# Down-projection biases of a mixture-of-experts layer: one matmul of rounded operands over 72 stacked rows in place of an f32 matmul over 8

### What does this kernel compute?

```python
xn = _layernorm(x)                                        # x: 16 x 256 x 128
x = x + attention(xn) + ffn(xn)

def ffn(x):                                               # 4096 tokens, E = 8, I = 256, D = 128
    logits = x @ router_weight.T + router_bias
    topk_logits, topk_idx = jax.lax.top_k(logits, 4)
    combine = zeros(N, E) with softmax(topk_logits) at topk_idx
    gate, up = split(einsum('nd,ejd->nej', x, gate_up_proj) + gate_up_proj_bias)
    gate, up = minimum(gate, 7.0), clip(up, -7.0, 7.0)
    act = (up + 1.0) * gate * sigmoid(1.702 * gate)
    out = einsum('nei,edi->ned', act, down_proj) + down_proj_bias
    return einsum('ned,ne->nd', out, combine)             # bias part: combine @ down_proj_bias
```

### What was edited?

The bias of the downs becomes one matmul of rounded operands (F32R) over a stack of 72 rows. Rows 0 to 7 hold rounded biases and rounded weights, rows 32 to 39 the remainders of the biases against rounded weights, rows 64 to 71 rounded biases against the remainders of the weights; the rows between are zero. VectorE writes the combine weights three times into a tile of 96 columns, TensorE transposes 72 of them, and ScalarE copies 72 rows twice, once in f32 with a scale per row and once rounded. GpSimd subtracts in each pass for the weights' remainders, and once for the biases' remainders; it clears the stacks at the start. The biases are loaded three times, and earlier than before.

```diff
+STACK = 64 + EXPERTS
-        dn_bias = sb("dn_bias", [EXPERTS, P])
+        dn_bias_raw = sb("dn_bias_raw", [STACK, P])
+        dn_bias = sb("dn_bias", [STACK, P], F32R)
+        comb_scale = sb("comb_scale", [STACK, 1])
-        neg_max = sb("neg_max", [HEADS, T])
+        stage = sb("stage", [STACK, T])
+        neg_max = stage[0:HEADS, :]
-        combine = sb("combine", [P, TILES, EXPERTS])
-        comb_t = sb("comb_t", [EXPERTS, T])
-        comb_scaled = neg_max[0:EXPERTS, :]
+        combine = sb("combine", [P, TILES, 96])
+        comb_t = sb("comb_t", [STACK, T], F32R)
+        comb_scaled = stage[0:EXPERTS, :]
...
             load_gu(1)
+            sp.wait_ge(stack_zero, 1)
+            for r in range(0, STACK, 32):
+                load("dn_bias", dn_bias_raw[r:r + EXPERTS, :], ins["dn_bias"])
...
             load("dn", dn_t[:], ins["dn_t"])
-            load("late_w", dn_bias[:], ins["dn_bias"])
...
-                    mm = nc.tensor.transpose(M1.ps[0:EXPERTS, q * P:q * P + P], combine[:, q, :], ident[:])
+                    mm = nc.tensor.transpose(M1.ps[0:STACK, q * P:q * P + P], combine[:, q, 0:STACK], ident[:])
...
                     pr.fill(Y)
+                    pe.wait_ge(comb_split, split_n.step())
                     nc.tensor.matmul(Y.ps[:], dn_bias[:], comb_t[:], start=True, stop=False)
...
-                nc.scalar.mul(comb_scaled, M1.ps[0:EXPERTS, :], 1.0 / ALPHA)
-                nc.scalar.copy(comb_t[:], M1.ps[0:EXPERTS, :]).then_inc(M1.free, 1)
+                nc.scalar.activation(stage[:], M1.ps[0:STACK, :], ACT.Copy, scale=comb_scale[:, 0:1])
+                nc.scalar.copy(comb_t[:], M1.ps[0:STACK, :]).then_inc(M1.free, 1)
...
-                nc.vector.tensor_tensor(combine[:], kept[:].rearrange("p (q e) -> p q e", q=TILES),
-                                        total_inv[:].unsqueeze(2).broadcast_to([P, TILES, EXPERTS]),
+                three = [P, TILES, 3, EXPERTS]
+                nc.vector.tensor_tensor(combine[:].rearrange("p q (s e) -> p q s e", s=3)[:, :, :, 0:EXPERTS],
+                                        kept[:].rearrange("p (q e) -> p q e", q=TILES).unsqueeze(2).broadcast_to(three),
+                                        total_inv[:].unsqueeze(2).unsqueeze(3).broadcast_to(three),
                                         ALU.mult).then_inc(combine_ready, 1)
...
+            def split_combine():
+
+                pool.wait_ge(M1.free, pr.skip(M1))
+                nc.gpsimd.tensor_tensor(comb_t[64:STACK, :], stage[64:STACK, :], comb_t[64:STACK, :].bitcast(F32),
+                                        ALU.subtract).then_inc(comb_split, 1)
+                pool.wait_ge(comb_split, split_n.step())
+
+            def split_dn_bias():
+
+                pool.wait_ge(loaded["dn_bias"], 16 * 3)
+                nc.gpsimd.tensor_copy(dn_bias[:], dn_bias_raw[:]).then_inc(dn_bias_hi, 1)
+                pool.wait_ge(dn_bias_hi, 1)
+                nc.gpsimd.tensor_tensor(dn_bias[32:32 + EXPERTS, :], dn_bias_raw[32:32 + EXPERTS, :],
+                                        dn_bias[32:32 + EXPERTS, :].bitcast(F32), ALU.subtract).then_inc(dn_bias_split, 1)
+                pool.wait_ge(dn_bias_split, 1)
...
             repeat_bias(1)
+            split_dn_bias()
+            split_combine()
             for k in range(FIRST - 1):
                 weigh(k)
...
                     if t + 2 < N:
                         inverse_std()
                     pr.skip(M0, 5)
-                    pr.skip(M1, 4)
+                    pool.wait_ge(rstd_ready, rstd_n.now())
+                    pool.wait_ge(xn_rev_ready, rev_n.now())
+                    split_combine()
+                    pr.skip(M1, 3)
                     for k in range(AHEAD - 1):
                         weigh(k)
```

More of the change, by code:

```diff
@@ L175, in build_layer @@
         BANKS = [GATE, UP, *S, PV, Y, M0, M1]
-        loaded = {n: sem(n + "_loaded") for n in ("attn_w", "first", "router", "ffn_bias", "v_w", "late_w", "dn", "hot", "x", "x_res",
+        loaded = {n: sem(n + "_loaded") for n in ("attn_w", "first", "router", "ffn_bias", "v_w", "late_w", "dn", "dn_bias", "hot", "x", "x_res",
                                                   *(f"gu{c}" for c in range(8)), *(f"bias{g}" for g in range(NG)))}
@@ L188, in build_layer @@
         shifted_ready, exps_ready, combine_ready = sem("shifted_ready"), sem("exps_ready"), sem("combine_ready")
+        stack_zero, dn_bias_hi, dn_bias_split, comb_split = sem("stack_zero"), sem("dn_bias_hi"), sem("dn_bias_split"), sem("comb_split")
         comb_stored, comb_loaded = sem("comb_stored"), [sem("comb_low_loaded"), sem("comb_high_loaded")]
@@ L363, in _ @@
             rows_n, max_n = pr.count(rows_loaded, 16), [pr.count(m, 16) for m in max_loaded]
-            comb_n, weighted_n = pr.count(combine_ready), pr.count(weighted)
+            comb_n, weighted_n, split_n = pr.count(combine_ready), pr.count(weighted), pr.count(comb_split)
             probs_n, rev_n = pr.count(probs_ready), pr.count(xn_rev_ready)
@@ L549, in body @@
                         pe.wait_ge(loaded["dn"], 16)
-                        pe.wait_ge(loaded["late_w"], 16 * 2)
+                        pe.wait_ge(loaded["late_w"], 16)
+                        pe.wait_ge(dn_bias_split, 1)
                     if k >= LAG:
@@ L726, in _ @@
             gate_up(0)
+            act.wait_ge(stack_zero, 3)
             copy_combine()
@@ L957, in _ @@
             invert_total()
+            dve.wait_ge(stack_zero, 4)
             combine_weights()
@@ L1054, in _ @@
             var_n, comb_n = pr.count(var_ready), [pr.count(c, 16) for c in comb_loaded]
-            act_n, free_n = pr.count(act_ready), pr.count(slot_free)
+            act_n, free_n, split_n = pr.count(act_ready), pr.count(slot_free), pr.count(comb_split)
+            rstd_n, rev_n = pr.count(rstd_ready), pr.count(xn_rev_ready)
             def inverse_std():
@@ L1059, in inverse_std @@
                 nc.gpsimd.tensor_tensor(rstd[:], var_eps[:], minus_half[:], ALU.pow).then_inc(rstd_ready, 1)
+                rstd_n.step()
             def split_x():
@@ L1066, in reverse_x @@
                 nc.gpsimd.tensor_copy(xn_rev[:], xn_t[:, ::-1]).then_inc(xn_rev_ready, 1)
+                rev_n.step()
             def split_qk(*banks):
@@ L1092, in _ @@
             nc.gpsimd.memset(minus_half[:], -0.5).then_inc(pool_step, 1)
+            nc.gpsimd.memset(dn_bias_raw[:], 0.0).then_inc(stack_zero, 1)
+            nc.gpsimd.memset(comb_scale[:], 1.0).then_inc(stack_zero, 1)
+            pool.wait_ge(stack_zero, 2)
+            nc.gpsimd.memset(comb_scale[0:EXPERTS, :], 1.0 / ALPHA).then_inc(stack_zero, 1)
+            pool.wait_ge(stack_zero, 3)
+            nc.gpsimd.memset(combine[:], 0.0).then_inc(stack_zero, 1)
             nc.gpsimd.memset(q_rows[:].bitcast(F32), 0.0).then_inc(filled, 1)
@@ L1114, in _ @@
             pr.skip(M0)
-            pr.skip(M1, 2)
+            pr.skip(M1)
             def body(t, last):
```

### What did one profiled run look like?

The page is one execution under the profiler, slowest core; times in us unless marked ns, Lnnn a source line. Parts: engine busy times, 40 slices in busy tenths (PEclk is TensorE's granted clock), DMA queues, the critical chain, the costliest instruction groups (busy, mean ns, idle before and its releaser), DMA issues.

```text
span 601.0 us, 9893 instructions
## 1 busy us (share of the span) xinstructions
PE 542.8 (90%) x3594; PEld 333.6 (56%) x3594; DVE 482.6 (80%) x922; ACT 457.6 (76%) x724; POOL 225.0 (37%) x189
## 2 busy tenths in 40 slices
PE   4879989999899998999989998999989999999994
PEld 3545556565565645655566554656546555575442
DVE  4899886987869886898769978689786988689871
ACT  2867677896788778878778867779778878887772
POOL 5674423532244321554125432254223433154300
PEclk9999999998999999999999999999999999999996
DMA  6950006100251005400071000710025000530000
GB/s 169 304 218 17 4 16 232 53 2 2 59 207 35 3 2 165 136 0 3 2 245 54 1 3 3 244 54 2 2 44 221 19 2 2 161 122 1 4 1 19
DMA packets 27377, 42.56 MB, mean 71 GB/s; under 512 B 2504, under 2 KB 17920, under 8 KB 25152
## 3 DMA queue, kind: packets, MB, share of 16 engines
q1 hardware_dynamic: 27040, 41.77, 21.3%
q10 hardware_dynamic: 288, 0.16, 0.1%
HBM read 26.82 MB, written 2.25 MB: 48 GB/s over the span
## 4 chain that ended last, share of the span: by engine, by line
PE 47%; DVE 33%; issue 9%; ACT 9%; DMA 1%; SPq 1%; POOL 0%; DVEq 0%; ACTq 0%; POOLq 0%
PE y L428 10%; DVE probs L910 10%; PE gate_up L370 6%; PE gate_up L372 5%; PE gate_up L371 5%; DVE row_max L901 5%; DVE u_buf L891 4%; DVE s_buf L896 4%; PE values_misc L474 4%; DVE row_max L902 3%; PE values_misc L444 2%; PE scores L444 2%; ACT scores L632 2%; PE scores L463 2%; PE values_misc L485 2%
## 5 line engine op out<-in xcount | busy, mean ns | idle before, releaser
L1080 POOL TENSOR_TENSOR aw_buf<-s_buf,comb_all 128x512 f32<-128x512 f32 x128 | 168.0, 1313 | 246.5 <-DVE s_buf L896 168.1
L370 PE MATMUL gate_up<-xn_hi,gu_lo 128*128 128x512 f32 x256 | 130.7, 511 | 10.9 <-DVE probs L910 5.9
L428 PE MATMUL y<-aw_buf,dn_t 128*128 128x512 f32 x256 | 137.3, 628 | 0.0
L686 ACT ACTIVATE probs<-probs 128x768 f32<-128x768 f32 x128 | 106.7, 844 | 37.9 <-DVE probs L910 36.6
L896 DVE SCALAR_TENSOR_TENSOR s_buf<-s_buf,u_buf 128x512 f32<-128x512 f32 x128 | 112.1, 875 | 4.3
L662 ACT ACTIVATE s_buf<-gate_up,gate_bias 128x512 f32<-128x512 f32 x128 | 87.6, 684 | 22.6 <-PE gate_up L372 20.7
L372 PE MATMUL gate_up<-xn_hi,gu_hi 128*128 128x512 f32 x256 | 100.9, 394 | 0.0
L371 PE MATMUL gate_up<-xn_lo,gu_hi 128*128 128x512 f32 x256 | 100.4, 392 | 0.0
L668 ACT ACTIVATE u_buf<-gate_up,up_bias 128x512 f32<-128x512 f32 x128 | 87.6, 685 | 2.5 <-PE gate_up L372 2.5
L910 DVE TENSOR_TENSOR probs<-scores,bias 128x768 f32<-128x768 f32 x64 | 60.8, 950 | 33.0 <-PE scores L463 32.9
L891 DVE TENSOR_SCALAR u_buf<-u_buf 128x512 f32<-128x512 f32 x128 | 71.2, 557 | 10.7 <-ACT u_buf L668 10.7
(11 more groups left out here) (116 smaller groups left out, 700.8 us busy)
## 6 DMA issues: line engine op xcount, KB each, us to landing
comb_all<-comb_dram SPq DMA_DIRECT2D x16, 1024.0 KB, 6.9
q_rows<-qk_hi SPq DMA_DIRECT2D x16, 256.0 KB, 6.3
k_rows<-qk_hi SPq DMA_DIRECT2D x16, 256.0 KB, 6.3
x_in<-in_x SPq DMA_DIRECT2D x8, 256.0 KB, 3.3
probs<-in_gu_t SPq DMA_DIRECT2D x8, 256.0 KB, 4.8
bias<-dist_dram SPq DMA_DIRECT2D x4, 512.0 KB, 5.9
q_rows<-qk_lo SPq DMA_DIRECT2D x8, 256.0 KB, 6.4
k_rows<-qk_lo SPq DMA_DIRECT2D x8, 256.0 KB, 6.1
```

What stands on the lines that cost most here:

```text
L370: nc.tensor.matmul(dst, lo, rhs_hi, start=True, stop=False)
L428: nc.tensor.matmul(Y.ps[:], dn_t[:, k, :], aw_buf[:, k % AW_SLOTS, :], start=False, stop=False).then_inc(slot_free, 1)
L686: nc.scalar.activation(p, p, ACT.Exp).then_inc(probs_ready, 1)
L1080: nc.gpsimd.tensor_tensor(aw_buf[:, k % AW_SLOTS, :], s_buf[:, k % SU_SLOTS, :], comb_all[:, k // 2, :], ALU.mult).then_inc(weighted, 1)
```

### How long did it take before?

| what | value |
|---|---|
| median of three runs | 601.15 us (601.1 to 602.31) |
| the profiled execution's own time | 602.85 us |
| its span in the profile | 601.0 us |
| mean granted clock of TensorE | 0.985 of full |
| busy TensorE, VectorE, ScalarE, GpSimd | 90%, 80%, 76%, 37% of the span |
| chain of waits that ended last | TensorE 47%, VectorE 33%, issue 9%, ScalarE 9% |

### What happened to the run time?

The edit cost 0.92% of the run time.

| | before | after |
|---|---|---|
| median of eight runs each | 601.38 us (599.38 to 605.58) | 607.54 us (605.3 to 609.79) |
| ratio after to before | | 1.0092, interval 1.0065 to 1.0119 |
| profiled execution's own time, span | 602.85 us, 601.0 us | 608.91 us, 606.3 us |
| mean granted clock of TensorE in the profile | 0.985 | 0.972 |
| busy TensorE, VectorE, ScalarE, GpSimd | 90%, 80%, 76%, 37% | 90%, 80%, 76%, 39% |

What follows compares the result with a forecast made beforehand. The prediction held that TensorE does not set the time at either changed place; the chain of waits, with VectorE's normalising on it, does. 601.15 + 3.0 - 0.3 to + 0.2 gave near 603.8 us, range 599.8 to 605.6.

Steps and rivals of the forecast that it cites:

- That TensorE would only wait longer: Ahead of chunk 10's scores: about 0.8 us freed in each of eight passes only lengthens TensorE's wait for ScalarE's copy.
- 0 us for the longer wait of TensorE: Shorter bias matmul before the first down: not in the chain of waits, so counted as 0 us gained or lost.
- Normalising held by GpSimd's subtraction: Normalising x in six passes: GpSimd's subtraction of about 1.3 us holds VectorE, about 0.5 us per pass, 3.0 us slower.
- The first pass: Start-up: splits and small loads may cost some 0.2 us, but GpSimd waits for a DMA anyway; -0.3 to +0.2 us.
- The wider combine weights, copies and transposes: Combine weights, 72-row copies and transposes in each pass: same column counts, hidden in waits, no cost.
- The strongest way to the other side: Freed 0.8 us reaches the end in most passes, normalising isn't held: 7 x 0.6 us off, 597 us; faster given 0.17.

### Why was the prediction wrong?

The prediction was 603.8 us with a range of 599.8 to 605.6; measured were 607.54 us. The side was right, the size was not, and the main cause of the outcome was not in it: the reason given for slower, GpSimd's subtraction, carried at most 1.3 of the 5.3 us between the two profiles. (The terms given, 601.15 + 3.0 - 0.3 to + 0.2, make 603.85 to 604.35 us, so 603.8 was the low end of the sum.)

**The main cause: the shorter bias matmul left TensorE idle long enough, at one place of each pass, for its clock to fall to half behind it.** The place is ahead of the scores of chunk 10, where TensorE waits for ScalarE's copy of the score bias. It waited 1.25 to 1.27 us there instead of 0.6 us, and in four of seven passes of the profile a stretch at 0.50 granted clock followed, one of them of double length. Together they cost 7.1 us (the kernel's lag behind the one before jumps at each), against 3.1 us for the two stretches that the kernel before has elsewhere. With the kernel before and only its bias matmul made one rounded pass over 8 rows, the ratio to before was 1.0076, with falls at the same place in three of seven passes. The whole change with the rounded matmul run four times, so that TensorE was idle 0.6 us again, gave 1.0008 and no fall there. The whole change with an f32 stack, idle 0.6 us, gave 1.004 and no fall there; why it is not nearer to 1 is not settled.

**That TensorE would only wait longer** was right as far as it went: the prediction said that the scores one chunk later wait for ScalarE and VectorE, so what the shorter matmul frees cannot move them. The freed time was 0.67 us a pass (from the bias matmul's start to the next one's, 1.00 us before and 0.33 us after), a bit less than the 0.8 us counted, and all of it turned up in the wait.

**The step that failed: 0 us for the longer wait of TensorE.** The prediction wrote "I count 0 us" and so took idle time of TensorE as free. The profile before gave a mean granted clock of 0.985 and closed at half clock, so the clock was a term of this kernel, and the prediction had none for it. By the measured runs that term is the largest: the median clock is 0.977 in eight runs of the kernel after and 0.985 in 19 of the kernel before, and in the runs of the kernel before alone, spans range from 598.4 us at clock 0.990 to 605.1 us at 0.973. The Trainium skill, page "Trainium Architecture — The Big Picture", section "What this means for kernel authors", says that TensorE runs at 1.2 or 2.4 GHz depending on recent activity; the traces agree, with granted clocks of 1.00 and 0.50 and no other.

**Normalising held by GpSimd's subtraction** was the right mechanism, mis-sized: 0.5 us in each of six passes was counted, 0.22 us measured (the four normalising instructions took 1.33 us instead of 1.11), so at most 1.3 us instead of 3.0. GpSimd's instruction covered 0.47 to 0.48 us from the start of the first normalising instruction, as forecast. But that instruction takes its own step of 0.26 us to the next in any case, and only the rest is lost. The Trainium skill, page "SBUF — State Buffer", section "Who interferes with whom", says that when VectorE works in a two-port mode, whichever of VectorE and GpSimd issues first holds the port pair they share for its whole instruction, and the other is blocked. The trace agrees with such a block, as the second normalising instruction starts 0.01 us behind the end of the subtraction (88.09 against 88.08 us in pass 0).

**The first pass** was put at -0.3 to +0.2 us and ended 0.4 us earlier; what of it came from which start-up change was not separated. **The wider combine weights, copies and transposes**, put at nothing, cost nothing that the profiles laid over each other show.

**The strongest way to the other side**, 597 us because the freed time reaches the end, did not happen: in no pass did the work behind that place start earlier for it.

### What carries over to other kernels?

Before shortening work on TensorE, look at what its next wait hangs on: if another engine ends it, the freed time becomes idle time, and idle time on TensorE is not free where it makes the clock fall. Read the granted clock by stretch and price a fall from a stretch of the same work at either level; here one cost 1.4 to 1.6 us, about twice what the shorter matmul freed. Filling the idle time can pay: three extra matmuls there, their results thrown away, took back about 5 of the 5.5 us. An extra product of GpSimd costs VectorE only where their instructions overlap, and only the part beyond what VectorE's instruction would have taken anyway.

### What did the runs show of the hardware that was not expected?

- Behind TensorE idle times of 0.56 to 0.64 us ahead of the scores of chunk 10 no half-clock stretch began in 21 passes (the kernel before, and the whole change with an f32 stack or with the matmul four times). Behind 1.22 to 1.27 us it began in 7 of 14 (the change, and the kernel before with one rounded pass over 8 rows), between 0.8 and 2.4 us after the matmuls had started again. Which of the 14 it hits is not settled, and neither is why idle times of about 1.15 us at the end of the attention, in six passes of the kernel after, were followed by none.
- The length of one idle time does not decide alone. At one place of the attention TensorE is idle for 0.42 us in each of 35 passes (five kernels), and a half-clock stretch began 2.1 to 2.4 us behind it in four of them: two in the kernel before, two in the change with an f32 stack.
- A fall does not always cost time. In the first pass four of the five profiles have one at 37.0 to 38.1 us, and against the kernel before, whose profile has none there, the starts of VectorE's instructions shift across it by no more than 0.06 us.
- A busy share does not show a slower clock: from 119 to 122 us TensorE was 98% busy at full clock with 16 matmuls, and 100% busy at half clock with 8.
- GpSimd's subtraction of 8 rows by 512 columns took 1.26 us, its product of 128 rows by 512 columns 1.31 us in the mean: between these two the number of rows hardly counts.
